# Half-size VectorE steps and a new instruction order in a planned nine-stage transformer kernel

## The edit

`halves` makes two steps of four tiles out of each step of statistics and each normalisation; the two transposes of a normalised tensor (`apart=True`) each need only their half. The squares of q and k are two steps, and the Newton iteration for the reciprocal root is cut into a step with the first guess and the first turn, and a step with the other two turns. The assumed time of some transfers is raised. All hand-set numbers of the planner are new, so the order of every engine is new.

```diff
-SHORT = dict(pe=4316.0, act=969.0, dve=1357.0, pool=17578.0, sp=22529.0)
+SHORT = dict(pe=11157.0, act=1112.0, dve=1162.0, pool=13529.0, sp=15443.0)
-WORTH = 93219.0
+WORTH = 23.0
...
+        def halves(kind, ns, needs, takes, **given):
+            first = add(kind, [("dve", ns, kind)], needs, takes, half=0, **given)
+            dst = first.use.get("dst")
+            second = add(kind, [("dve", ns, kind)], needs, {}, half=1, to=dst, **given)
+            first["to"] = dst
+            return first.use, [first[kind], second[kind]]
+
         def layernorm(src, src_ready, ring, also={}):
-            s = add("stats", [("dve", 2300, "stats")], dict(src=src_ready), b=b, src=src)
-            s = add("rstd", [("pool", 2000, "rstd")], dict(v=[s["stats"]]), b=b, of="mv")
-            s = add("norm", [("dve", 2130, "norm")], dict(v=[s["rstd"]]), dict(dst=ring, **also), b=b, src=src, ring=ring.name, at=0)
-            return (s.use["dst"], [s["norm"]], *[s.use[x] for x in also])
+            use, v = halves("stats", 1190, dict(src=src_ready), {}, b=b, src=src)
+            r = add("rstd", [("pool", 2000, "rstd")], dict(v=v), b=b, of="mv")
+            use, n = halves("norm", 1070, dict(v=[r["rstd"]]), dict(dst=ring, **also), b=b, src=src, ring=ring.name, at=0)
+            return (use["dst"], n, *[use[x] for x in also])
...
-        def transposed(src, c0, w, dst, off, ready, scale=None):
+        def transposed(src, c0, w, dst, off, ready, scale=None, apart=False):
...
-                s = add("turn", [("pe", 437, "turn_mm"), ("act", on_act(512), "turned")], dict(src=ready), takes,
+                s = add("turn", [("pe", 437, "turn_mm"), ("act", on_act(512), "turned")], dict(src=ready[g:g + 1] if apart else ready), takes,
...
-                        dmas=lambda s, n=n: [("q_in%s" % s.use["qo"].i, n, 2000, 1300)])
+                        dmas=lambda s, n=n: [("q_in%s" % s.use["qo"].i, n, 2000 if A.tiled else 3600, 1300)])
...
-            s = add("qk_squares", [("dve", 2980, "qk_squares")], dict(a=added), heads=heads, D=D)
-            s = add("qk_rstd", [("dve", 14 * 300, "qk_rstd")], dict(v=[s["qk_squares"]]), heads=heads, D=D)
+            squares = [add("qk_squares", [("dve", 1530, "qk_squares")], dict(a=added), heads=heads, D=D, g=g)["qk_squares"] for g in range(2)]
+            s = add("qk_rstd", [("dve", 8 * 300, "qk_rstd")], dict(v=squares), heads=heads, D=D, turns=(0, 1))
+            s = add("qk_rstd", [("dve", 6 * 300, "qk_rstd")], dict(v=[s["qk_rstd"]]), heads=heads, D=D, turns=(1, 3))
...
             def norm(s):
-                b, src, dst = s["b"], tokens(s["src"]), XN if s["ring"] == "XN" else HB[s.use["dst"].i]
+                b, src, dst = s["b"], tokens(s["src"]), XN if s["ring"] == "XN" else HB[s["to"].i]
                 w.wait_all(s.needs["v"])
-                w.wait_all(s.use["dst"].after)
-                for i in range(NT):
+                w.wait_all(s["to"].after)
+                for i in range(4 * s["half"], 4 * s["half"] + 4):
```

More of the change, by code:

```diff
@@ L19 @@
 HOP = 200.0
-LEADS = dict(full=(2075, -1582, 2002, -3166), ffn1=(-5446, 2390, -1503, 3532), causal=(-1867, -5502, -261, -2126), local=(-2472, -1041, -3204, 2208), ffn2=(-2837, 8071, 3011, 541), padded=(-780, 543, 1134, -165), moe1=(4124, -3793, 2105, 1583), sink=(-14, 854, 434, 2880), moe2=(3151, -2635, -2559, -3240))
-URGENT = dict(back=-2970, biased=-4082, combine=267, consts=5641, dest=-5589, divide_causal=-3142, divide_full=-5035, divide_local=2609, divide_padded=-798, divide_sink=-10087, down=1655, experts_in=-627, gate_exp=-5036, gate_w=1021, k_padded=-2967, kv_global=57, latent=-2311, load_causal=-1024, load_full=-14382, load_local=3434, load_padded=3649, load_sink=-1054, mbd=-669, mixed=648, narrow=765, norm=4614, ones=-4606, out=38, padding=-1034, product_causal=112, product_full=2152, product_local=-2955, product_padded=-6058, product_sink=1490, project_causal=3496, project_full=-5876, project_local=-2580, project_padded=-1206, project_sink=4356, q_global=-3287, qk_rstd=-9612, qk_scaled=-6441, qk_squares=3159, qkv=2440, ranks=-4105, residual=1579, route=3440, rows_in=6522, rstd=8700, scaled=-1554, scaled_dirs=4821, scatter=1765, scores_causal=140, scores_full=-1440, scores_local=3231, scores_padded=-563, scores_sink=-607, sink_v=3194, slot_load=-202, slot_turn=-140, split_all=1788, split_hi=4797, split_lo=-2230, split_out_causal=2686, split_out_full=-1442, split_out_local=1006, split_out_padded=-6322, split_out_sink=1697, squares=-6443, stats=1382, store=1788, top_full=-1381, top_padded=335, top_sink=2060, tops_full=2185, tops_out_full=-1516, tops_out_padded=2191, tops_out_sink=-4787, tops_padded=7954, tops_sink=4781, tops_turn=3608, turn=3616, turn_add=2731, turn_mul=4936, up=-205, v_full=122, v_padded=-4368, weights=-1485, widen=1056, with_h=1170, zero=4406)
@@ L22 @@
-SHORT = dict(pe=4316.0, act=969.0, dve=1357.0, pool=17578.0, sp=22529.0)
+LEADS = dict(full=(5063, -547, 2085, -2840), ffn1=(-6400, 1627, -1096, 4957), causal=(54, -5736, -1367, -2749), local=(-2636, -1615, -5478, 3020), ffn2=(-3258, 9491, 1441, 1455), padded=(-1962, 1730, 1085, 979), moe1=(3134, -4138, 357, 1463), sink=(-1210, -77, 23, 1054), moe2=(2749, -2480, -4340, -3462))
+URGENT = dict(back=-3506, biased=-5935, combine=319, consts=4035, dest=-5697, divide_causal=-2703, divide_full=-2829, divide_local=3284, divide_padded=-2887, divide_sink=-9054, down=729, experts_in=119, gate_exp=-3622, gate_w=2387, k_padded=-3320, kv_global=-2214, latent=-543, load_causal=3483, load_full=-14326, load_local=4842, load_padded=2319, load_sink=-947, mbd=-2260, mixed=2073, narrow=-2041, norm=3783, ones=-5258, out=193, padding=-1968, product_causal=-2921, product_full=2694, product_local=-2203, product_padded=-7021, product_sink=662, project_causal=2355, project_full=-3769, project_local=-656, project_padded=-3190, project_sink=6135, q_global=-3450, qk_rstd=-10794, qk_scaled=-6544, qk_squares=4980, qkv=3434, ranks=-1982, residual=-1448, route=2423, rows_in=5664, rstd=5973, scaled=-2700, scaled_dirs=5834, scatter=328, scores_causal=-926, scores_full=-1931, scores_local=5012, scores_padded=-1005, scores_sink=-865, sink_v=2353, slot_load=618, slot_turn=316, split_all=2763, split_hi=5096, split_lo=-3657, split_out_causal=3641, split_out_full=-3315, split_out_local=1950, split_out_padded=-2846, split_out_sink=729, squares=-7009, stats=2790, store=423, top_full=-1926, top_padded=-392, top_sink=2203, tops_full=2117, tops_out_full=-4515, tops_out_padded=1964, tops_out_sink=-5048, tops_padded=6794, tops_sink=3126, tops_turn=5002, turn=3929, turn_add=2745, turn_mul=3164, up=-752, v_full=-2037, v_padded=-2236, weights=432, widen=1857, with_h=2464, zero=5030)
@@ L372, in batch @@
         state = dict(x=[given("x_in%d" % b, 16, 5300.0 + 2700.0 * b)], q=[], k=[], h=None)
+        def halves(kind, ns, needs, takes, **given):
[4 more added lines that the diff above has]
+            return first.use, [first[kind], second[kind]]
         def layernorm(src, src_ready, ring, also={}):
-            s = add("stats", [("dve", 2300, "stats")], dict(src=src_ready), b=b, src=src)
-            s = add("rstd", [("pool", 2000, "rstd")], dict(v=[s["stats"]]), b=b, of="mv")
-            s = add("norm", [("dve", 2130, "norm")], dict(v=[s["rstd"]]), dict(dst=ring, **also), b=b, src=src, ring=ring.name, at=0)
-            return (s.use["dst"], [s["norm"]], *[s.use[x] for x in also])
+            use, v = halves("stats", 1190, dict(src=src_ready), {}, b=b, src=src)
+            r = add("rstd", [("pool", 2000, "rstd")], dict(v=v), b=b, of="mv")
+            use, n = halves("norm", 1070, dict(v=[r["rstd"]]), dict(dst=ring, **also), b=b, src=src, ring=ring.name, at=0)
+            return (use["dst"], n, *[use[x] for x in also])
         def normed_twice(src, src_ready):
[L382 to L386, removed]
+            use, v = halves("stats", 1190, dict(src=src_ready), {}, b=b, src=src)
+            r = add("rstd", [("pool", 2700, "rstd")], dict(v=v), b=b, of="both")
+            one, xn = halves("norm", 1070, dict(v=[r["rstd"]]), dict(dst=XN), b=b, src=src, ring="XN", at=8)
+            two, h = halves("norm", 1070, dict(v=[r["rstd"]]), dict(dst=HB), b=b, src=src, ring="HB", at=0)
+            return two["dst"], h, one["dst"], xn
         def biased(name, ready):
@@ L570, in full_prologue @@
             to_x["ready"] = biased("outb", ready)
-            xt, t, read = transposed(("XN", xn), 0, 128, XT, 0, ready)
+            xt, t, read = transposed(("XN", xn), 0, 128, XT, 0, ready, apart=True)
             xn.give(*read)
@@ L649, in normed_h @@
                 xn, ready = rms(state["h"]["use"], state["h"]["ready"])
-            xt, t, read = transposed(("XN", xn), 0, 128, XT, 0, ready, scale=("n1w", which))
+            xt, t, read = transposed(("XN", xn), 0, 128, XT, 0, ready, scale=("n1w", which), apart=len(ready) == 2)
             xn.give(*read)
@@ L720, in padded_prologue @@
```

(38 more changed lines are left out.)

## What the kernel has to compute

```python
for b in range(4):                       # x[b]: 1024 x 128, float32
    x = x + attention_full(layernorm(x))         # 16 heads of 8
    x = x + ffn(layernorm(x))                    # 128 -> 512 -> 128
    h = layernorm(x)
    h = h + causal_attention(rmsnorm(h))         # rope, then q and k each times
    h = h + local_attention(rmsnorm(h))          #   rsqrt(mean(square) + eps) per head
    x = x + h
    x = x + ffn(layernorm(x))
    x = x + padded_window_attention(layernorm(x))
    h = layernorm(x); x = h + moe(rmsnorm(h))    # 8 experts, top 2
    x = x + sink_window_attention(layernorm(x))  # 8 heads of 16, rope
    h = layernorm(x); x = h + moe(rmsnorm(h))
```

## Baseline

| what | value |
|---|---|
| time, median of 3 runs | 2379.64 us (2376.46 to 2381.22) |
| the profiled execution | 2379.16 us, span 2377.3 us |
| TensorE matmuls busy | 2162.4 us (91%) |
| VectorE busy | 1659.1 us (70%) |
| ScalarE busy | 1426.8 us (60%) |
| GpSimd busy | 669.9 us (28%) |
| granted TensorE clock, mean | 0.980 |
| chain that ended last | PE 60%, DVE 14%, ACT 11%, issue 6%, DMA 4%, POOL 3% |

### Its profile

One profiled execution on the slowest core, in us unless ns is written; L12 is line 12 of the kernel. 1 busy time (PEld: TensorE's weight loads), 2 busy tenths in 40 slices (PEclk: granted clock), 3 DMA queues, 4 the chain that ended last, 5 costly groups with the idle time before them and its releaser, 6 DMA issues.

```text
span 2377.3 us, 62620 instructions
## 1 busy us (share of the span) xinstructions
PE 2162.4 (91%) x26186; PEld 1226.2 (52%) x26210; DVE 1659.1 (70%) x3679; ACT 1426.8 (60%) x2105; POOL 669.9 (28%) x602
## 2 busy tenths in 40 slices
PE   5888998999999989999999999899999999989987
PEld 2222232232232423433464487566688887867886
DVE  8998888786788777521567264778686678776754
ACT  1267757868888788888777756455534424334332
POOL 3400000020020201321024434341355544523653
PEclk8999999999999999999999999999999999999998
DMA  6701200211022110311232175223375665734775
GB/s 172 236 18 22 54 17 18 59 36 28 19 68 56 46 24 24 91 45 42 48 86 75 42 205 150 74 69 90 97 216 161 187 181 150 224 86 124 226 230 162
DMA packets 160745, 235.23 MB, mean 99 GB/s; under 512 B 21968, under 2 KB 81872, under 8 KB 160208
## 3 DMA queue, kind: packets, MB, share of 16 engines
q1 hardware_dynamic: 145456, 206.81, 31.5%
q0 software_dynamic: 9984, 20.73, 2.5%
q10 hardware_dynamic: 5024, 3.67, 0.6%
HBM read 156.28 MB, written 73.88 MB: 97 GB/s over the span
## 4 chain that ended last, share of the span: by engine, by line
PE 60%; DVE 14%; ACT 11%; issue 6%; DMA 4%; POOL 3%; SPq 1%; DVEq 0%; POOLq 0%; ACTq 0%
PE PS L1182 14%; ACT PT L1344 9%; PE PS L1162 8%; PE PS L1231 8%; DVE MS L1586 6%; PE PS L1131 6%; PE PS L1248 4%; PE PS L1118 3%; PE PS L1031 2%; PE PS L992 2%; PE PS L1021 2%; PE PS L1192 2%; PE PS L1111 2%; DVE XN L1441 1%; PE PS L1042 1%
## 5 line engine op out<-in xcount | busy, mean ns | idle before, releaser
L1344 ACT ACTIVATE PT<-PS 128x1024 f32<-128x1024 f32 (+5 forms) x1200 | 1013.1, 905 | 363.0 <-PE PS L1162 348.9
L1586 DVE TENSOR_REDUCE MS<-PS 128x2 f32<-128x1024 f32 (+3 forms) x736 | 782.4, 1098 | 194.2 <-PE PS L1131 190.5
L1182 PE MATMUL PS<-PT,VA 128*9 128x512 f32 (+8 forms) x6720 | 560.1, 433 | 15.7 <-ACT PT L1344 14.7
L1162 PE MATMUL PS<-QO,KO 64*64 64x512 bf16 (+6 forms) x6240 | 422.9, 307 | 40.4 <-ACT PT L1344 30.6
L1162 PEld LDWEIGHTS PS<-QO,KO 64*64 64x64 bf16 (+2 forms) x6240 | 179.0, 106 | 285.8 <-ACT PT L1344 176.8
L1131 PE MATMUL PS<-KO,QO 61*64 61x512 bf16 (+2 forms) x3520 | 288.8, 330 | 35.9 <-DVE MS L1586 22.3
L1231 PE MATMUL PS<-SG,WB 128*128 128x128 f32 x2208 | 281.9, 280 | 10.7 <-DMA WB<-in_mW 9.1
L1231 PEld LDWEIGHTS PS<-SG,WB 128*128 128x128 f32 x2208 | 265.0, 195 | 19.5 <-DMA WB<-in_mW 11.2
L1131 PEld LDWEIGHTS PS<-KO,QO 61*64 61x64 bf16 (+1 forms) x3520 | 127.8, 105 | 239.2 <-DVE MS L1586 136.6
L1824 POOL DMA_INDIRECT scr_o<-SG,TO x184 | 180.7, 982 | 197.3 <-ACT SG L1379 168.2
L1182 PEld LDWEIGHTS PS<-PT,VA 128*9 128x9 f32 (+2 forms) x6720 | 125.9, 90 | 178.4 <-issue 107.1
(11 more groups left out here) (182 smaller groups left out, 2458.2 us busy)
## 6 DMA issues: line engine op xcount, KB each, us to landing
WB<-in_mW SPq DMA_DIRECT2D x184, 384.0 KB, 4.0
PT<-scr_y SPq DMA_DIRECT2D x40, 264.0 KB, 4.5
PT<-scr_o SPq DMA_DIRECT2D x16, 512.0 KB, 5.0
QO<-scr_q_full SPq DMA_DIRECT2D x32, 192.0 KB
KO<-scr_k_full SPq DMA_DIRECT2D x32, 192.0 KB
QO<-scr_q_causal SPq DMA_DIRECT2D x32, 192.0 KB
QO<-scr_q_local SPq DMA_DIRECT2D x32, 192.0 KB
QO<-scr_q_padded SPq DMA_DIRECT2D x32, 192.0 KB
```

The costliest lines, as they stand in the source:

```text
L1162: p = mm(pb[c:c + n, h2, at:at + tn], k[:, k0 + c:k0 + c + n], q[:, t0:t0 + tn], start=not masked, stop=True, skip_group_check=masked)
L1182: p = mm(bank[32 * h:32 * h + D + 1, c0:c0 + tn], va[0:n, :], pt[0:n, plane, at:at + tn], start=s["first"] and j == 0, stop=s["last"] and ...
L1344: e = activation(pt[0:r, 0:n, a:b], ps[0:r, 0:n, a:b], ACT.Exp, scale=s["A"].scale)
L1586: v.tensor_reduce(to, got, AX.X, ALU.max).then_inc(S["top"], 1)
```

## Expected

The prediction took TensorE to bound the kernel and summed 3 (normalisations) + 2 (squares and roots) + 8 (new order) = 13 us off 2379.6 us, giving 2367 us, range 2338 to 2396 us.

## Timing with the edit

The edit cost 0.64% of the run time.

The changed kernel takes 2393.63 us (median of 13 runs, 2383.3 to 2403.45), the kernel before 2377.81 us (13 runs, 2371.64 to 2388.87). The ratio is 1.0064, 95% interval [1.0047, 1.0081]: slower by 15 us. The profiled execution of after was one of its shortest, 2385.73 us, so its trace (6.6 us longer than that of before) shows less than half of the difference.

The account below looks back on a forecast made before the run.

Parts of the forecast that it names:

- The new order brings 8 us net: Order of every engine: freer mode changes reach waits for exponentials and idle time at both kernel ends; 8 us net, an estimate.
- Halved normalisations let transposes begin earlier, 3 us: TensorE's waits for normalisation: transposes needing only their half begin earlier, 1.4 us at the start, 1 to 2 us elsewhere.
- the 1.4 us counted there: Kernel's first wait, before the first transpose: waiting for four of eight normalisation instructions lets it begin about 1.4 us earlier.
- Smaller steps for squares and roots, 2 us: VectorE: PSUM maxima go between smaller steps, freeing TensorE's banks earlier; about 2 us of 22.3 us waits.
- The other side: 300 more changes of mode, 2400 us: TensorE: some 300 more mode changes cost 40 us, better placed work returns 20 us; 2400 us; slower by over 0.2%: 0.23.
- TensorE bounds the kernel: Whole kernel: TensorE busy 2162.4 of 2377.3 us, so only some 215 us idle and order-caused busy time can be won.

## Review

### Why the prediction was wrong

**The main cause: the newly planned order leaves TensorE idle longer; it accounts for some 9.5 of the 15 us.** The kernel went from 2377.8 to 2393.6 us. With all half-size steps kept but every engine in the order of before, the kernel took 1.0024 times the time before (interval [1.0010, 1.0037]); with the new order it took 1.0064 ([1.0047, 1.0081]). Put together, the intervals leave room for 4 to 15 us. In the traces TensorE's waits sum to 184.5 us in the first and 193.0 us in the second. Waits for a normalisation went from 5 places to 12 (16.6 us before, 27.1 after), and waits for the gated values of the experts from 3.4 to 12.8 us over all lines. Fewer waits for transfers gave some back (expert weights 9.1 to 4.8 us).

- *"The new order brings 8 us net."* This is the step that failed: the order cost some 9.5 us. It was read as freedom gained. But the planner's numbers are tuned together: in the kernel before, changing one of them alone, the weight on staying in a mode, made it 3.2% slower (2454.2 us) with all steps the same and only the order, the banks and 100 more filler matmuls (they compute nothing and fill pauses of the plan) different. An order is only as good as the length that it reaches. By the planner's own assumed durations the program after is 17.8 us longer than the one before (2337.1 against 2319.3 us), part of which may lie in the changed assumptions, and the chip took some 15 us more; with the one weight changed it was 69.7 us by the plan and 75.7 us on the chip. The planned length was to be had before any run and had the right sign; the profile before could not tell it.
- *"Halved normalisations let transposes begin earlier, 3 us."* In the old order with half-size steps, letting each transpose wait for its half alone shortened the waits for the normalisation in the traces from 18.5 to 15.2 us. In the time it was worth nothing that could be measured (ratio to before 1.0024 with half waits, 1.0021 without). The kernel's first wait was 12.8 us before, 13.5 us with half steps and no half waits, and 12.5 us with both, so the 1.4 us counted there were mostly spent by the half steps. In the new order taking the half waits away cost 15 us (2408.3 us), so the mechanism exists, but the order had spent it: it puts transposes right behind their halves and waits there anyhow, 27.1 us against 16.6 before the change. The Trainium skill (Perfetto Trace Analysis, Optimizing Scalar/DVE Operations) says that breaking up instructions on an engine that isn't saturated may let work be completed sooner when it causes bubbles elsewhere. Here groups of instructions were cut, and the times agree only for the order that was built on it (15 us; in the old order none).
- *"Smaller steps for squares and roots, 2 us."* Nothing that could be measured: in the old order the ratio was 1.0024 with them halved and 1.0026 with them whole. Waits for the maxima were 37.4 us with the halving and 38.2 us without (37.5 us before).
- *Missing from the sum: half-size steps cost.* The sum put them at nothing. They cost about 5.7 us in the old order, and the cost sits in the statistics and normalisations. VectorE was busy 1664.3 us against 1659.1. The 512 statistics instructions alone kept it busy 6.9 us more in groups of four. How this reaches the end is not shown: TensorE's waits in that trace were no longer than before, but the profiled execution (2380.5 us) was one of the three shortest of eight. With only statistics and normalisations halved, an execution of 2384.35 us had no longer waits either (183.7 against 186.0 us); it had 7.5 us more busy TensorE, at a granted clock of 0.977 against 0.980. With all steps halved and no half waits, one of 2385.07 us had 190.8 us of waits and only 1.1 us more busy time. So both forms occur.
- *"The other side: 300 more changes of mode, 2400 us."* The time was close, the reason wrong: the new order has 1561 changes where the old had 1574, the old program with that one weight changed has 1595, and TensorE's busy time is the same (2163.2 against 2162.4 us).
- *TensorE bounds the kernel.* This held; every longer kernel here shows it in TensorE's idle or busy time. The range (2338 to 2396 us) contained the time, but the forecast leaned to the wrong side of the time before.

What stays open: which of the planner's changed numbers costs what (none was tried alone except the weight on the mode); whether the new numbers would cost as much with the steps whole, as the order was only compared with half-size steps; and why the half-size statistics cost 5.7 us and not nothing, given 30% of VectorE's time idle.

### What to carry to other kernels

When an order is fixed by a searched planner, a change of the steps and the new search are two changes: keep the old order for the new steps first, as here, and the cost or gain of each stands alone. Ask the planner for the length of both orders before reading anything else; here it had the right sign both times (18 us planned and 15 measured, 70 and 76). Count its fillers as well: the order with the longest pauses also had 100 more of them, and they show as busy time. A dependency cut in half is worth something only where the waiting engine stands right behind it, and cutting groups of short instructions can cost on the engine that does them (6.9 us over 512 instructions here).

### What the runs showed of the hardware that was not expected

The length of an execution goes with its granted clock, also where the program is the same. Over the 15 listed executions of after the mean granted clock ran from 0.984 (span 2381.5 us) to 0.973 (span 2401.7 us), so a thousandth of clock goes with 20.2 / 11 = 1.8 us; a line through 13 executions of before gives 1.0 us. The mean was 0.9783 for after and 0.9801 for these 13: 1.8 thousandths, an estimated 2 to 3 us of the 15. Whether longer waits lower the clock, or the clock varies by itself and lengthens the work, no run here separates. With the one weight of the planner changed (2454.2 us) the clock was 0.971, and of TensorE's 36.1 us more busy time 25.6 us were additional fillers.

The two levels are seen directly in narrow windows of before:

```profile
12.00:36.00 24.00, 18.61 (x92) 12.65 (x92) 22.11 (x72) 7.00 (x12) 5.31 (x8) 1.00 0.35 73
36.00:40.00 4.00, 1.25 (x12) 0.36 (x12) 4.00 (x6) 0.00 (x0) 0.00 (x0) 0.73 1.03 308
40.00:64.00 24.00, 17.96 (x82) 5.23 (x83) 21.36 (x21) 2.39 (x4) 9.29 (x5) 0.50 0.91 250
64.00:240.00 176.00, 148.46 (x1424) 36.79 (x1422) 163.96 (x177) 101.68 (x105) 25.45 (x12) 1.00 0.30 89
```

A granted 1.00 is the level of 2.4 GHz and 0.50 that of 1.2 GHz. The clock fell between 36 and 40 us, in which TensorE was busy 1.25 us, and was back at 1.00 soon after 64 us; from 40 to 64 us TensorE was busy 18 of 24 us. The Trainium skill (TensorE: Matmul & The Clock Gate, What's actually happening) describes the low level as the default that activity releases, and this stretch agrees. Over long windows the busy share does not order the clock: before the change 368.8 of 400 us busy (600 to 1000 us) went with 1.00, and more, 372.7 us (1400 to 1800 us), with 0.96:

```profile
1400.00:1800.00 400.00, 372.66 (x6410) 281.77 (x6410) 287.13 (x812) 193.72 (x367) 149.66 (x138) 0.96 0.43 118
```

A VectorE instruction can be drawn out far beyond its usual length: the normalisation of one tile took 340 ns in the median, and 2905 ns at the longest (2398 ns in the kernel before). All five of these instructions of before that took over 1 us, and both of after, ran while GpSimd did an elementwise TENSOR_TENSOR of 1024 elements a partition (2.1 to 2.4 us), and ended 0.08 to 0.15 us behind its end. The longest, in the group at 1909 us shown above, ran from 1910.88 to 1913.79 us, and the GpSimd instruction ended at 1913.69 us. Beside GpSimd's indirect transfers alone the same instruction took 516 to 561 ns. In total such stretching did not grow with the change (some 8 us before, 6 us after, counting those over 500 ns), so it is not what made the kernel slower. No run moved the two apart, so that the one draws out the other is argued from the times alone.
